# A transformer layer whose instruction order is dealt out by a list scheduler: new durations in the scheduler's table

**Profiler page.** One profiled execution on the slowest core, in us unless ns is written; L12 is line 12 of the kernel. 1 busy time (PEld: TensorE's weight loads), 2 busy tenths in 40 slices (PEclk: granted clock), 3 DMA queues, 4 the chain that ended last, 5 costly groups with the idle time before them and its releaser, 6 DMA issues.

```text
span 1513.4 us, 25742 instructions
## 1 busy us (share of the span) xinstructions
PE 1393.9 (92%) x8288; PEld 650.6 (43%) x8288; DVE 1154.5 (76%) x4106; ACT 943.2 (62%) x1742; POOL 450.5 (30%) x640
## 2 busy tenths in 40 slices
PE   5789999999999998999989999999999999899975
PEld 3313445344543454433554335434454335434332
DVE  4598789967879867886879878798778777797533
ACT  2207766667667766666667666676667666576762
POOL 3204323332134321433224322344204332232232
PEclk9759999999999999999999999999999999999997
DMA  7903533432504444044441615244330344300100
GB/s 195 213 8 76 94 71 64 64 77 48 107 23 84 99 85 71 22 71 91 85 71 44 88 57 103 50 84 84 70 74 22 64 98 85 43 2 15 32 12 28
DMA packets 67013, 104.90 MB, mean 69 GB/s; under 512 B 12224, under 2 KB 37952, under 8 KB 66880
## 3 DMA queue, kind: packets, MB, share of 16 engines
q1 hardware_dynamic: 66880, 103.26, 35.1%
HBM read 69.14 MB, written 33.55 MB: 68 GB/s over the span
## 4 chain that ended last, share of the span: by engine, by line
PE 72%; DVE 14%; DMA 4%; issue 3%; ACT 3%; SPq 2%; POOL 1%; POOLq 0%; DVEq 0%; ACTq 0%
PE ps L671 16%; PE ps L650 15%; PE ps L635 13%; DVE ps L881 9%; PE ps L703 7%; PE ps L719 6%; PE ps L755 6%; DMA qst<-mrow 4%; PE ps L745 2%; PE ps L693 2%; PE ps L762 2%; SPq L1084 2%; PE ps L737 2%; DVE rmax L881 2%; PE ps L730 2%
## 5 line engine op out<-in xcount | busy, mean ns | idle before, releaser
L881 DVE CUSTOM_DVE_ANT_0 ps<-ps,mask 128x512 f32<-128x512 f32 (+3 forms) x1024 | 582.6, 619 | 189.2 <-PE ps L635 187.6
L787 ACT ACTIVATE prob<-ps 128x512 f32<-128x512 f32 (+1 forms) x1216 | 606.2, 595 | 175.5 <-PE ps L650 167.7
L635 PE MATMUL ps<-kst,qst 96*128 96x512 bf16 (+3 forms) x1536 | 445.1, 347 | 34.7 <-DVE rmax L881 23.0
L650 PE MATMUL ps<-qst,kst 98*128 98x512 bf16 (+3 forms) x1536 | 400.0, 335 | 30.3 <-DMA qst<-mrow 23.1
L1001 POOL TENSOR_SCALAR_AFFINE_SELECT prob<-prob 128x512 f32<-128x512 f32 x256 | 162.0, 636 | 651.1 <-ACT prob L787 649.4
L671 PE MATMUL ps<-prob,vaug 128*32 128x512 f32 (+3 forms) x3072 | 286.6, 492 | 2.3 <-ACT prob L787 1.0
L881 DVE CUSTOM_DVE_ANT_0 ps<-ps,mask,rmax 128x384 f32<-128x384 f32 (+3 forms) x512 | 255.7, 555 | 25.2 <-PE ps L635 21.1
L635 PEld LDWEIGHTS ps<-kst,qst 96*128 96x128 bf16 x1536 | 137.9, 99 | 261.8 <-issue 103.5
L650 PEld LDWEIGHTS ps<-qst,kst 98*128 98x128 bf16 x1536 | 140.5, 99 | 205.6 <-issue 63.4
L881 DVE DVE_READ_ACCUMULATOR2_ANT rmax<- 128x1 f32 x1536 | 217.0, 141 | 0.0
L671 PEld LDWEIGHTS ps<-prob,vaug 128*32 128x32 f32 x3072 | 81.0, 109 | 138.2 <-issue 116.0
(11 more groups left out here) (59 smaller groups left out, 1217.2 us busy)
## 6 DMA issues: line engine op xcount, KB each, us to landing
parts_scratch<-parts SPq DMA_DIRECT2D x32, 768.0 KB, 4.3
qst<-parts_scratch SPq DMA_DIRECT2D x192, 128.0 KB, 4.9
kst<-parts_scratch SPq DMA_DIRECT2D x192, 128.0 KB, 7.6
xin<-x_dram SPq DMA_DIRECT2D x16, 512.0 KB, 6.3
xres<-x_dram SPq DMA_DIRECT2D x8, 1024.0 KB, 8.4
out_dram<-y SPq DMA_DIRECT2D x16, 512.0 KB, 3.0
qst<-mrow SPq DMA_DIRECT2D x64, 8.0 KB, 1.9
wqkv<-w_qkv_t_dram SPq DMA_DIRECT2D x1, 768.0 KB, 7.1
```

The lines of the kernel that those rows point to most:

```text
L635: mm = nc.tensor.matmul(bank("max", r, g, i, kc, m)[:, a * n:(a + 1) * n], qst[0:STACK, g, j, i * P:(i + 1) * P], kst[0:STACK, g, j, kc * ...
L650: mm = nc.tensor.matmul(bank("scores", r, s, m)[:, i * n:(i + 1) * n], kst[0:ROWS, g, j, kt * P:(kt + 1) * P], qst[0:ROWS, g, j, q0:q0 + n ...
L787: nc.scalar.activation(prob[:, slot % RING, js[0]:js[-1] + 1, 0:n], bank("scores", r, s, m)[:, 0:len(js) * n].rearrange("p (j n) -> p j n" ...
L881: ins = nc.vector.tensor_tensor_reduce(out=scored, in0=scored, in1=mask[:, m0:m0 + n], scale=1.0, scalar=row if kc else NEG, op0=ALU.add, ...
```

**Old kernel.**

| | before |
|---|---|
| time, median of 3 runs | 1516.97 us |
| time of the profiled execution | 1515.11 us |
| its span in the trace | 1513.4 us |
| TensorE busy | 1393.9 us (92%) |
| VectorE busy | 1154.5 us (76%) |
| ScalarE busy | 943.2 us (62%) |
| GpSimd busy | 450.5 us (30%) |
| mean granted TensorE clock | 0.938 of full speed |
| TensorE's share of the chain that ended last | 72% |

**Computes.**

```python
def reference(x, w_qkv, w_o, U1, V1, b1, U2, V2, b2):      # x: (8, 1024, 256) f32
    def attn(x):                                           # 16 heads of 16 dimensions
        Q, K, V = einsum('bsm,qhkm->qbhsk', x, w_qkv)
        scores = einsum('bhsk,bhtk->bhst', Q, K) / sqrt(16)
        probs = softmax(where(causal, scores, -inf), axis=-1)
        attn = einsum('bhst,bhtk->bhsk', probs, V)
        return einsum('bsd,md->bsm', concat_heads(attn), w_o)
    def ffn(x):                                            # 256 -> 64 -> 1024 -> 64 -> 256
        H = gelu(x @ U1 @ V1 + b1)
        return H @ U2 @ V2 + b2
    x = x + layernorm(attn(layernorm(x)))
    x = x + layernorm(ffn(layernorm(x)))
    return x
```

**Modification.** The table of durations in `length` gets other numbers, and one line is new in the loop that deals out: a normalisation ("norm") on VectorE is reckoned to start no earlier than GpSimd's model clock. No instruction, tile, transfer or due number is touched. A "pv" item on TensorE is shorter in the new table (998 to 880 ns at full width, 356 to 242 at the least); a piece of "qk", "v", "wo" or "low" and an item of "res" are twice as long (431 to 862 ns); "hid" and a piece of "back" go from 1190 and 1010 to 862 ns. VectorE's items become some per cent shorter, except the added part of the fourth statistics (280 to 416 ns) and that of second chunks of maxima.

```diff
             if eng == "PE":
                 if kind == "pv":
-                    return {512: 998, 384: 783, 256: 571, 128: 356}[width(item[2] % NS)[1]]
+                    return {512: 880, 384: 668, 256: 455, 128: 242}[width(item[2] % NS)[1]]
                 if kind == "scores":
-                    return {512: 218, 384: 164}[width(item[2] % NS)[1] * len(heads(item[2] % NS, item[3]))]
+                    return {512: 217, 384: 164}[width(item[2] % NS)[1] * len(heads(item[2] % NS, item[3]))]
                 if kind == "max":
-                    return {512: 218, 384: 164}[keys(item[3], item[4]) * len(sharing(keys(item[3], item[4]), item[5]))]
-                return {"xT": 218, "attT": 218, "x2T": 218, "o": 218, "m": 109, "hid": 1190, "back": 1010, "low": 431,
-                        "qk": 431, "v": 431, "wo": 431, "res": 431}[kind]
+                    return {512: 217, 384: 164}[keys(item[3], item[4]) * len(sharing(keys(item[3], item[4]), item[5]))]
+                return {"xT": 218, "attT": 218, "x2T": 218, "o": 218, "m": 120}.get(kind, 862)
             if eng == "ACT":
                 if kind == "scores":
-                    return {512: 480, 384: 375}[width(item[2] % NS)[1] * len(heads(item[2] % NS, item[3]))]
-                return {"hid": 586, "gelu": 6600, "m": 180}.get(kind, 480)
+                    return {512: 477, 384: 370}[width(item[2] % NS)[1] * len(heads(item[2] % NS, item[3]))]
+                return {"hid": 570, "gelu": 6550, "m": 160}.get(kind, 485)
             if eng == "DVE":
                 if kind == "max":
                     n = keys(item[3], item[4])
-                    return {512: 630, 384: 500, 256: 365, 128: 255}[n] * len(sharing(n, item[5])) + 60 * item[4]
+                    return {512: 617, 384: 483, 256: 360, 128: 240}[n] * len(sharing(n, item[5])) + (
+                        {512: 54, 384: 54, 256: 90, 128: 130}[n] * item[4])
                 if kind == "qk":
-                    return 690 + (1300 if item[1] == 0 and item[2] == 0 else 0)
-                return {"stats": 338 + (280 if item[-1] % TC == TC - 1 else 0), "norm": 430, "o": 720, "m": 260,
-                        "res": 680}[kind]
+                    return 605 + (1200 if item[1] == 0 and item[2] == 0 else 0)
+                return {"stats": 326 + (416 if item[-1] % TC == TC - 1 else 0), "norm": 323, "o": 630, "m": 205,
+                        "res": 608}[kind]
             if eng == "POOL":
                 if kind == "qk":
-                    return 1800 if item[1] or item[2] else 0
-                return {"mask": 650, "root": 1300, "add": 750}[kind]
+                    return 1820 if item[1] or item[2] else 0
+                return {"mask": 600, "root": 1330, "add": 730}[kind]
...
             (start, _), eng, name = best
             queue, at = line[eng][name], head[eng][name]
+            if eng == "DVE" and name.startswith("norm"):
+                start = max(start, clock["POOL"])
             for _, item in queue[at:at + (2 if name == "pv" else 1)]:
```

**After the run.** Change in run time: +0.9%.

The changed kernel took 1531.01 us (median of 4 runs, 1530.13 to 1532.62), the kernel before 1515.82 us beside it. The ratio is 1.009 with an interval of 1.0067 to 1.0114: it is slower by about 15 us, where 1509 us was forecast, with a range of 1492 to 1527.

The account below looks back on a forecast made before the run. TensorE was taken to bound the kernel where the elements overlap. From 1517 us, 7 us of idle time over seven elements and 1 us at the start were subtracted, giving 1509 us, 8 times in 10 between 1492 and 1527.

Parts of the forecast that it names:

- TensorE bounds the kernel, only waits and clock can move.: Where the elements overlap: TensorE bounds; only order and banks can change, so only waits, clock and shape switches can move.
- The new table is nearer to the chip, so the model won't run ahead.: TensorE's durations: output projection piece 865 ns, tables 431 old, 862 new; model neither ahead in projecting nor behind in attention.
- The transfer's modelled duration isn't touched, so most of the wait stays.: Next element's first scores waiting for the maxima's rows, an 8.31 us transfer in the chain: most of that wait stays.
- A tenth to a fifth of the idle time comes back, 7 us, and 1 us at the start.: TensorE's remaining idle time: about 1.0 us an element back, 7 us over seven; VectorE's order at the start saves 1 us.
- The strongest way to the other side is that the rows go behind the stacks' transfers and the wait grows by 2 us in each of seven elements, for 1530 us.: Element boundaries: last maxima before the boundary or rows behind stacks, 8.31 us wait up 2 us each; no own chance given.
- All ways of being slower: Whole kernel: slower by over 0.2%, chance 0.28, against 0.58 for faster by over 0.2% and 0.14 for within 0.2%.

**Why the prediction was wrong.**

**The main cause.** The new durations of TensorE's items made an order in which TensorE waits longer, and once more often, for the small transfer that carries the maxima's rows into the queries' stack; this transfer stands in SyncE's order behind the twelve transfers of a stack (the split queries and keys of a later group). TensorE waited 39.2 us in eight places for it, against 23.1 us in seven before. With the rows issued ahead of the stack, and nothing else touched, the changed kernel took 1475.1 us and the kernel before 1485.0 us: the loss of 15 us became a gain of 10 us. So what the change costs lies in this one meeting of transfers. The 10 us on the good side are the rest of the new order and the clock together: 5.0 us of them are the records of the feed-forward part's "back" product (88.5 against 83.5 us busy), which run partly at the lower clock, and no run parts the two.

**"TensorE bounds the kernel, only waits and clock can move."** Right. TensorE was busy 92% of the span in both kernels, with the same number of records. The changed kernel's span is 15.0 us longer: 6.2 us of it TensorE is idle and 8.8 us it is busy. What switches between shapes of matmul do in that was not measured.

**"The new table is nearer to the chip, so the model won't run ahead."** The first half stands: a piece of the output projection took 865 ns against 862 in the new table and 431 in the old. It stands for "back" too, where the prediction had it the other way: the 1.11 us a piece that it read contained the lower clock, and with the clock held at 1.00 a piece took 895 ns (sixteen records, four pieces, in 3.58 us), against 862 in the new table and 1010 in the old. What was drawn from it does not. The kernel before with TensorE's new durations alone took 1529.6 us, and with all the other new entries alone 1514.0 us, so the better numbers are what cost the time. At the boundary before element 5 (elements are numbered from 0) the two kernels had about the same time between the transposition of the maxima and the first scores, 15.8 us before and 15.5 us after, but TensorE had matmuls for 12.07 us of it before and for 10.54 us after. That the model puts less work there since each piece counts double is my reading of the table; which entry of TensorE's does it was not tried.

**"The transfer's modelled duration isn't touched, so most of the wait stays."** This is the step that failed: the sum had no term for a longer wait, and it grew from 23.1 to 39.2 us. It is set by the transfer's place in SyncE's order and by the work that TensorE has left meanwhile, and the table sets both. The place costs twice, in the 5.5 to 7.0 us that the stack's issue takes and in the landing, 6.3 to 8.7 us after the issue behind a stack against 1.8 to 2.9 us elsewhere. The model has the first (twelve times 480 ns) but not the second: its table of how long a transfer takes to land, `lands`, gives the rows 2.1 us wherever they stand, in both kernels. So the 8.31 us that the prediction saw in the chain were about four times what the scheduler reckoned with, and so it could not see what this place costs. Whether a longer landing in the model would make a better order was not tried. The second element's first group shows the place: in the kernel before, the rows were issued at 232.11 us and the stack after them, and TensorE didn't wait; in the changed one, the stack was issued from 226.43 us on and the rows at 232.39 us, and TensorE waited 4.6 us. The other boundaries show the work left: 5.0 us of wait before element 5 against 3.7 us.

**"A tenth to a fifth of the idle time comes back, 7 us, and 1 us at the start."** The start gave more than that: the first scores by keys came at 112.8 us against 119.8 us. All of it was lost in the 162 us that follow, where TensorE waited 9.3 us for the rows against 0.9. In the six elements after that, from the second group of element 1 to the second group of element 7, TensorE's idle time fell by only 1.3 us (53.8 against 55.1 us), though it waited 7.8 us longer for the rows there.

**"The strongest way to the other side is that the rows go behind the stacks' transfers and the wait grows by 2 us in each of seven elements, for 1530 us."** This is the mechanism that happened, and 1531.0 us were measured; that the number fits so well is partly luck, since the kernel also came to its first scores 7.0 us earlier, and over the whole span TensorE was busy 8.8 us longer, and neither was in that reckoning. The wait grew by 16.1 us in all: by 1.3 us on average at the six boundaries where both kernels wait, by 3.8 us ahead of the first element's last group, and by 4.6 us where only the changed kernel waits. All ways of being slower had 0.28 together, though SyncE's order at a boundary stood in the trace and would have shown the rows behind a stack already.

**How the wait became time.** Not all of it is idle time. After a wait TensorE also works more slowly. At the boundary before element 5 of the kernel before it stood idle from about 950.3 to 954.0 us; the granted clock stayed at 1.00 (2.4 GHz) until about 952.6 us, fell to 0.50 (1.2 GHz) and rose again at about 959.5 us; TensorE had been busy since 954.0. It falls too around each "back" product of the feed-forward part (before one of them, from 1009 to 1014 us of the kernel before, TensorE was busy for only 2.7 of 5 us); there it averaged 0.66 over 10 us of the changed kernel. The Trainium skill, TensorE: Matmul & The Clock Gate, section on HAM oscillation, says that a wait for a DMA between groups of matmuls can throttle TensorE, so that the matmuls after it start at the lower clock; by that rule the trace agrees, with 0.83 over the 20 us of the boundary and 1.00 there once the rows went first.

Issuing the rows first gave the changed kernel 24.8 us more of the traced span than it gave the kernel before. Of these, 12.8 us were TensorE's idle time and 12.0 us its busy time, so about half of the turn came as longer matmuls. 10.3 of the 12.0 us stand in the records of "back" (in the kernel before they took 84.5 us, and 88.5 with the rows first, in the changed one 89.8 and 83.5). Yet the clock at the "backs" isn't the cause of the loss: with extra matmuls that held it at 1.00 there, both kernels gained (to 1502.8 and 1520.0 us) and stayed 17.3 us apart. Why the clock at the "backs" moved with the order of these issues was not found, so how much of the loss is the wait itself and how much the clock after it stays open.

**What to carry to other kernels.**

A scheduler's table that is nearer to the measured durations doesn't have to give a faster order: it places everything anew, and one small, late transfer that comes to stand behind a long batch of issues can take back more than the rest gains. So before such a change is judged, look in the issuing engine's timeline at what stands ahead of every transfer that the bounding engine waits for, and try the two orders of these issues alone. Read a small transfer's landing at that very place and not as a median over the kernel: here the median of 1.9 us hid the 6.3 to 8.7 us of the places that counted. And when two schedules differ by a per cent, compare them once more with the wait that both share removed: here that turned the verdict round.

**What the runs showed of the hardware.**

The issue alone of twelve transfers of 128 KB occupied SyncE for 5.5 to 7.0 us, and the 8 KB issued directly behind them landed 6.3 to 8.7 us after their own issue, at 15 places in two kernels; issued ahead of them, or away from them, they landed in 1.8 to 2.9 us (medians of each pair of transfers). Filling TensorE's waits with matmuls whose result was already there made the kernel before faster, 1502.8 us against 1515.6 us: added work that raised the granted clock around the "backs" of the feed-forward part from 0.79 over 8 us to 1.00 over 10 us of the filled kernel was worth more than it cost.

```profile
1012.00:1020.00 8.00, 7.06 (x25) 2.10 (x25) 7.90 (x33) 4.95 (x6) 1.27 (x2) 0.79 1.10 129
```

```profile
1004.00:1014.00 10.00, 9.51 (x51) 3.30 (x54) 9.63 (x37) 6.09 (x7) 1.92 (x4) 1.00 1.10 128
```
